# Output weights cast to bf16 during attention, the output projection ahead of the gate, and one transpose of 128x2048 per block of gate weights

**Profiler page.** One profiled execution on the slowest core, in us unless ns is written; L12 is line 12 of the kernel. 1 busy time (PEld: TensorE's weight loads), 2 busy tenths in 40 slices (PEclk: granted clock), 3 DMA queues, 4 the chain that ended last, 5 costly groups with the idle time before them and its releaser, 6 DMA issues.

```text
span 2944.0 us, 37256 instructions; the slowest of 8 cores (2867.0 to 2944.0 us)
## 1 busy us (share of the span) xinstructions
PE 2249.2 (76%) x12416; PEld 1129.6 (38%) x12416; DVE 1479.1 (50%) x3433; ACT 633.9 (22%) x1372; POOL 108.0 (4%) x202
## 2 busy tenths in 40 slices
PE   1665551399888877888878887169999899998997
PEld 1555551244343333333333333024443334433433
DVE  1444557510377766677777777232533425344341
ACT  0000000000365554455555555100000000000000
POOL 0000000000000000000000000000000000000000
PEclk8766765599999998899999999679999999999998
DMA  8222204464367768666676665798798987989973
GB/s 202 87 87 86 90 26 172 129 143 72 66 111 101 109 99 101 106 97 103 102 104 103 100 99 96 198 291 126 180 183 160 207 134 179 173 159 200 154 158 86
DMA packets 516011, 381.23 MB, mean 129 GB/s; under 512 B 454000, under 2 KB 455152, under 8 KB 502512
## 3 DMA queue, kind: packets, MB, share of 16 engines
q1 hardware_dynamic: 470864, 249.85, 43.1%
q0 software_dynamic: 22368, 87.04, 19.3%
q10 hardware_dynamic: 22592, 41.95, 4.8%
HBM read 314.77 MB, written 33.55 MB: 118 GB/s over the span
## 4 chain that ended last, share of the span: by engine, by line
PE 44%; DVE 19%; DMA 17%; SPq 12%; issue 6%; ACT 1%; DVEq 1%; ACTq 0%; POOL 0%; POOLq 0%
PE ps_c L1108 12%; PE ps_c L1089 6%; PE ps_cq L570 5%; PE ps_kv L450 5%; SPq L1063 4%; DMA wo_r<-wout_c 4%; DVE m_part L871 3%; SPq L1066 3%; SPq L1239 3%; DMA x_t<-x_own 3%; DMA PT<-P 3%; PE ps_o L762 3%; DMA out_own<-x_t 2%; DVE stats L399 2%; PE ps_p L704 2%
## 5 line engine op out<-in xcount | busy, mean ns | idle before, releaser
L1089 PE MATMUL ps_c<-wg_r,xnT 128*128 128x512 bf16 x2048 | 465.9, 391 | 110.2 <-DMA wg_r<-w_nat 106.7
L1108 PE MATMUL ps_c<-wo_r,oT 128*128 128x512 bf16 x2048 | 452.2, 383 | 27.8 <-DMA wo_r<-wout_c 23.8
L1170 DVE TENSOR_SCALAR w_nat<-q_st,sz_sb 128x128 bf16<-128x128 int32 x1024 | 266.9, 339 | 189.5 <-DMA wg_r<-w_nat 167.2
L1089 PEld LDWEIGHTS ps_c<-wg_r,xnT 128*128 128x128 bf16 x2048 | 203.1, 100 | 373.0 <-issue 148.5
L1108 PEld LDWEIGHTS ps_c<-wo_r,oT 128*128 128x128 bf16 x2048 | 200.4, 99 | 279.6 <-issue 47.0
L991 ACT ACTIVATE P<-ps_s,m_diag 128x256 bf16<-128x256 f32 (+3 forms) x256 | 203.6, 795 | 311.6 <-DVE m_diag L881 311.1
L762 PE MATMUL ps_o<-PT,vq 128*128 128x512 bf16 (+3 forms) x512 | 129.5, 407 | 137.4 <-DMA PT<-P 137.4
L731 PE MATMUL ps_s<-kn,qn 128*128 128x512 bf16 (+1 forms) x640 | 191.3, 364 | 50.0 <-ACT P L991 49.9
L881 DVE TENSOR_REDUCE m_diag<-ps_s 128x1 f32<-128x256 f32 (+3 forms) x256 | 211.2, 825 | 27.8 <-DVE ps_s L878 1.8
L1144 ACT ACTIVATE g_keep<-g_keep 128x512 f32<-128x512 f32 x64 | 39.9, 629 | 832.1 <-DVE g_keep L1191 831.9
L437 PE MATMUL ps_tA<-ident_bf_s,xnb 128*128 128x128 bf16 x512 | 59.1, 307 | 186.4 <-DVE xnb L408 184.0
(11 more groups left out here) (77 smaller groups left out, 2149.3 us busy)
## 6 DMA issues: line engine op xcount, KB each, us to landing
q_st<-q_c SPq DMA_DIRECT2D x64, 1024.0 KB, 7.4
xa<-x_full SPq DMA_DIRECT2D x16, 2048.0 KB, 7.7
wo_r<-wout_c POOLq DMA_DIRECT2D x64, 512.0 KB, 12.1
xaq<-x_own SPq DMA_DIRECT2D x8, 2048.0 KB, 8.0
x_t<-x_own ACTq DMA_DIRECT2D x64, 256.0 KB, 6.9
out_own<-x_t ACTq DMA_DIRECT2D x64, 256.0 KB, 6.4
wqd_cb<-wqd_t POOLq DMA_DIRECT2D x12, 1024.0 KB, 8.5
wqun<-wqun_t POOLq DMA_DIRECT2D x16, 768.0 KB, 14.1
```

What stands on the lines that cost most here:

```text
L1089: mm = pe.matmul(ps_c[rt][:], xnT[:, K * NT + rt * 128:K * NT + rt * 128 + 128], wg_r[b % 3][:, k * 512:k * 512 + 512], start=(K == 0), st ...
L1108: mm = pe.matmul(ps_c[rt][:], oT[:, K * NT + rt * 128:K * NT + rt * 128 + 128], wo_r[b % 3][:, k * 512:k * 512 + 512], start=(K == 0), sto ...
L1170: op = ve.tensor_scalar(out=w_nat[b % 2][:, w:w + 128], in0=q_st[b % 2][:, w:w + 128], scalar1=sz_sb[oc % 2][:, col:col + 1], scalar2=sz_s ...
```

**Timings so far.**

- median of 3 runs: 2948.26 us (2937.91 to 3028.77)
- profiled execution, its own time: 2945.53 us
- span of the slowest core, 3; of all cores: 2944.0 us; 2867.0 to 2944.0 us
- mean granted TensorE clock of core 3: 0.884 of full speed
- busy over the span: PE, DVE, ACT: 2249.2 us (76%), 1479.1 us (50%), 633.9 us (22%)
- DMA queue q0 (GpSimd's casting loads and stores): 87.04 MB, 19.3% of 16 engines' span
- window 900 to 1800 us (attention): PE busy, DMA share: 740.64 us of 900, 0.68
- window 1870 to 1990 us (into the last stage): PE busy, granted clock, DMA share: 51.28 us of 120, 0.69, 1.03
- window 2360 to 2480 us (last stage): PE busy, granted clock, DMA share: 109.12 us of 120, 0.96, 0.88
- last stage, busy: L1089 (gate), L1108 (projection) matmuls: 465.9 us, 452.2 us
- chain of waits, around the start of the last stage: last product of attention ends at 1867.69 us; the first gate matmul begins at 1957.44 us

**Reference program.**

```python
def reference(hidden_states, w_q_down, w_q_up_nope, w_q_up_rope, w_kv_down, w_k_rope,
              w_uk, w_uv, w_out, qweight, scales, scaled_zeros, bias):
    x = hidden_states                                   # (4, 2048, 4096) f32
    xn = layernorm(x)
    # attention, 32 heads of 128 + 64 rotary
    c_q, c_kv = xn @ w_q_down, xn @ w_kv_down           # 1536 and 512 wide
    scores = (q_nope . k_nope + rope(q) . rope(k)) / sqrt(192)
    out = softmax(causal(scores)) @ v                   # (4, 2048, 32*128)
    s = out @ w_out                                     # 4096 x 4096
    # gate: 4 bit integers (kept as int32), a scale and a zero per group of 128
    w = qweight * scales + scaled_zeros                 # (4096 out, 32, 128)
    g = silu(einsum('bsi,oi->bso', xn, w) + bias)
    return x + s * g
```

**Modification.** Five things change. (1) During the first 30 heads GpSimd also issues 64 DMAs that cast `wout_c` (f32) into a DRAM scratch `wo_scr` (bf16), two or three right behind each head's first store; the last stage then loads `wo_r` from `wo_scr` in bf16. (2) In each column block the projection comes first: ScalarE copies its result out of PSUM (`s_keep`, which frees the bank), and then the gate runs; the bias is added in PSUM, silu writes `g_t`, which frees the bank, and VectorE interleaves `add_bias` with `multiply`. (3) TensorE no longer waits for the last store before the last stage; the first two quarters of the heads, the first three projection blocks and the first gate blocks are loaded (the first two gate blocks dequantised too) near the end of attention, into memory that the up-projection weights have left. (4) A gate block is turned by one transpose of 128x2048 instead of four of 128x512. (5) For that `wg_r` is laid out with output tile outside and input block inside, and the gate's matmuls read their 512 moving columns as four runs of 128.

```diff
+    wo_scr = nc.dram_tensor("wo_scr", [8, 8, 128, 4, 512], BF16, kind="Internal").ap()
...
+        def after_projections(en):
+            en.wait_ge(p_mm, keys_kept(H - 1))
+            en.wait_ge(q1_mm, H)
...
+        def load_heads(en, q4):
+            en.dma_start(out=oT[q4][:].rearrange("p (j n) -> p j n", j=8),
+                         in_=oT_scr[q4 * 1024:q4 * 1024 + 1024, :].rearrange("(j p) n -> p j n", p=128)
+                         ).then_inc(or_ld[q4], 16)
...
+        def load_out_weights(en, b):
+            en.dma_start(out=wo_r[b % 3][:].rearrange("p (k n) -> p k n", k=4), in_=wo_scr[b // 8, b % 8]
+                         ).then_inc(wo_ld[b % 3], 16)
...
         # gpsimd, attention, for each head h
                 store(h, 0)
+                if h < 30:
+                    for b in range(64 * h // 30, 64 * (h + 1) // 30):
+                        gp.dma_start(out=wo_scr[b // 8, b % 8], in_=wout_c[b // 8, b % 8]).then_inc(wc_st, 16)
                 p = h // 2
                 if h % 2 == 0 and p + 2 < 16:
...
+                if h == H - 1:
+                    after_projections(gp)
+                    gp.wait_ge(wc_st, 16 * 64)
+                    for b in range(3):
+                        load_out_weights(gp, b)
...
         # vector, end of attention
+            for b in range(2):
+                dequantise(ve, b)
...
         # scalar, attention, for each head h
+                if h == H - 2:
+                    after_projections(ac)
+                    load_scales(ac, 0)
+                    load_ints(ac, 0)
+                    load_ints(ac, 1)
+                    for g in range(2):
+                        ac.wait_ge(o_st[g], 16 * 16)
+                    load_heads(ac, 0)
+                    load_heads(ac, 1)
...
         @blk.tensor
         def _(pe):
-            after_attention(pe)
+
+            pe.wait_ge(e_done, 12 * H)
+            pe.wait_ge(p_cp, keys_kept(H - 1))
+            pe.wait_ge(q1_cp, H)
             for oc in range(8):
...
+                for kb in range(8):
+                    b = oc * 8 + kb
+                    if oc == 0 and kb % 2 == 0:
+                        pe.wait_ge(xr_ld[kb // 2], 16)
+                    pe.wait_ge(wT_ld[b % 3], 16 * (b // 3 + 1))
+                    for rt in range(8):
+                        if kb == 0:
+                            pe.wait_ge(sp_cp, 8 * oc + rt + 1)
+                        for k in range(4):
+                            K = kb * 4 + k
+                            r0 = K % 8 * NT + rt * 128
+                            mm = pe.matmul(ps_c[rt][:].rearrange("p (o n) -> p o n", o=4),
+                                           xnT[K // 8][:, r0:r0 + 128],
+                                           wg_r[b % 3][:].rearrange("p (o k n) -> p o k n", o=4, k=4)[:, :, k, :],
+                                           start=(K == 0), stop=(K == 31))
...
         # scalar, last stage
+            load_heads(ac, 2)
+            load_heads(ac, 3)
             for q4 in range(4):
...
+                load_rows_T(ac, q4)
...
+                    ac.copy(s_keep[rt][:], ps_c[rt][:]).then_inc(sp_cp, 1)
...
-                    ac.activation(g_keep[rt][:], g_keep[rt][:], AF.Silu).then_inc(g_silu, 1)
+                    if i >= 2:
+                        ac.wait_ge(y_mul, i - 1)
+                    ac.activation(g_t[i % 2][:], ps_c[rt][:], AF.Silu).then_inc(g_silu, 1)
...
         # vector, last stage
             for oc in range(8):
...
+                for kb in range(3, 8):
+                    dequantise(ve, 8 * oc + kb)
+                add_bias(8 * oc)
+                for rt in range(1, 8):
+                    add_bias(8 * oc + rt)
+                    multiply(8 * oc + rt - 1)
+                multiply(8 * oc + 7)
                 for rt in range(8):
                     add_rows(8 * oc + rt)
...
         # sync, last stage
-                for ot in range(4):
-                    sp.dma_start_transpose(
-                        out=wg_r[b % 3][:].rearrange("p (k n) -> p k n", k=4)[:, :, ot * 128:ot * 128 + 128],
-                        in_=w_nat[b % 2][:, ot * 512:ot * 512 + 512]).then_inc(wT_ld[b % 3], 16)
...
+                sp.dma_start_transpose(out=wg_r[b % 3][:].rearrange("p (c n) -> p c n", c=16),
+                                       in_=w_nat[b % 2][:]).then_inc(wT_ld[b % 3], 16)
```

More of the change, by code:

```diff
@@ L183, in build_nc @@
         nc.const_aps.register(F32, -1.0, cf_sb[:, 4:5])
-        c_kvT = sb(es_att, "c_kvT", [128, 4 * SEQ], BF16)
-        c_qT = sb(es_att, "c_qT", [128, 12 * NT], BF16)
+        es_proj = top.enter_context(ExitStack())
+        c_kvT = sb(es_proj, "c_kvT", [128, 4 * SEQ], BF16, side="right")
+        c_qT = sb(es_proj, "c_qT", [128, 12 * NT], BF16, side="right")
         es_kr = ExitStack()
@@ L228, in build_nc @@
         es_xn.close()
+        wqun_bf = [sb(es_proj, f"wqun{i}", [128, 12 * 256], BF16, side="right") for i in range(2)]
+        wqur_bf = [sb(es_proj, f"wqur{i}", [128, 12 * 128], BF16, side="right") for i in range(2)]
+        wukT_bf = [sb(es_proj, f"wukT{i}", [128, 4 * 256], BF16, side="right") for i in range(2)]
+        wuvT_bf = [sb(es_proj, f"wuvT{i}", [128, 4 * 512], BF16, side="right") for i in range(2)]
         with ExitStack() as ph:
[L230 to L233, removed]
             qn = [sb(ph, f"qn{i}", [128, NT], BF16) for i in range(2)]
@@ L257, in build_nc @@
             ps_o = psum(ph, "ps_o", [128, 512], F32)
+        es_proj.close()
+        oT = [sb(top, f"oT{i}", [128, 8 * NT], BF16, side="right") for i in range(2)]
+        wo_r = [sb(top, f"wo_r{i}", [128, 4 * 512], BF16, side="right") for i in range(3)]
+        q_st = [sb(top, f"q_st{i}", [128, 4 * 512], I32, side="right") for i in range(2)]
+        w_nat = [sb(top, f"w_nat{i}", [128, 4 * 512], BF16, side="right") for i in range(2)]
+        sz_sb = [sb(top, f"sz_sb{i}", [128, 256], F32, side="right") for i in range(2)]
         es_att.close()
-        xnT = sb(top, "xnT", [128, 32 * NT], BF16)
-        oT = sb(top, "oT", [128, 32 * NT], BF16)
-        wo_r = [sb(top, f"wo_r{i}", [128, 4 * 512], BF16) for i in range(3)]
+        oT += [sb(top, f"oT{i}", [128, 8 * NT], BF16) for i in range(2, 4)]
+        xnT = [sb(top, f"xnT{i}", [128, 8 * NT], BF16) for i in range(4)]
         wg_r = [sb(top, f"wg_r{i}", [128, 4 * 512], BF16) for i in range(3)]
-        g_keep = [sb(top, f"g_keep{i}", [128, 512], F32) for i in range(8)]
-        bias_bc = [sb(top, f"bias_bc{i}", [128, 512], F32) for i in range(2)]
+        s_keep = [sb(top, f"s_keep{i}", [128, 512], F32) for i in range(8)]
+        g_t = [sb(top, f"g_t{i}", [128, 512], F32) for i in range(2)]
+        bias_bc = sb(top, "bias_bc", [128, 512], F32)
         x_t = [sb(top, f"x_t{i}", [128, 512], F32) for i in range(3)]
         ps_c = [top.enter_context(nc.psum_tensor(f"ps_c{i}", [128, 512], F32)) for i in range(8)]
-        q_st = [sb(top, f"q_st{i}", [128, 4 * 512], I32) for i in range(2)]
-        w_nat = [sb(top, f"w_nat{i}", [128, 4 * 512], BF16) for i in range(2)]
-        sz_sb = [sb(top, f"sz_sb{i}", [128, 256], F32) for i in range(2)]
         const_ld = sem("const_ld")
@@ L332, in build_nc @@
         o_st = [sem(f"o_st{i}") for i in range(2)]
+        wc_st = sem("wc_st")
+        or_ld = [sem(f"or_ld{i}") for i in range(4)]
         xr_ld = [sem(f"xr_ld{i}") for i in range(4)]
-        or_ld = [sem(f"or_ld{i}") for i in range(4)]
         wo_ld = [sem(f"wo_ld{i}") for i in range(3)]
@@ L342, in build_nc @@
         wT_ld = [sem(f"wT_ld{i}") for i in range(3)]
-        b_ld = [sem(f"b_ld{i}") for i in range(2)]
+        b_ld = sem("b_ld")
+        sp_mm = sem("sp_mm")
+        sp_cp = sem("sp_cp")
         gp_mm = sem("gp_mm")
@@ L346, in build_nc @@
         g_silu = sem("g_silu")
-        sp_mm = sem("sp_mm")
         y_mul = sem("y_mul")
@@ L587, in _, with load_ints, load_scales, load_rows_T @@
                          in_=xnT_own[:].rearrange("p (j n) -> p j n", j=32)).then_inc(xs_st, 16)
+        def after_projections(en):
+            en.wait_ge(p_mm, keys_kept(H - 1))
+            en.wait_ge(q1_mm, H)
+        def load_ints(en, b):
+            en.dma_start(out=q_st[b % 2][:].rearrange("p (t n) -> p t n", t=4), in_=q_c[b // 8, b % 8]
+                         ).then_inc(qs_ld[b % 2], 16)
+        def load_scales(en, oc):
+            en.dma_start(out=sz_sb[oc % 2][:], in_=sz_c[oc]).then_inc(sz_ld[oc % 2], 16)
+        def load_heads(en, q4):
+            en.dma_start(out=oT[q4][:].rearrange("p (j n) -> p j n", j=8),
+                         in_=oT_scr[q4 * 1024:q4 * 1024 + 1024, :].rearrange("(j p) n -> p j n", p=128)
+                         ).then_inc(or_ld[q4], 16)
+        def load_rows_T(en, q4):
+            en.dma_start(out=xnT[q4][:].rearrange("p (j n) -> p j n", j=8),
+                         in_=xn_scr[q4 * 1024:q4 * 1024 + 1024, :].rearrange("(j p) n -> p j n", p=128)
+                         ).then_inc(xr_ld[q4], 16)
```

(92 more changed lines are left out.)

17 lines of the change are left out of this document (removed).

**After the run.** New time over old: 1.0061, so slower.

| | before | after |
|---|---|---|
| median | 2950.31 us (20 runs beside it) | 2965.3 us (2941.74 to 3130.14, 20 runs) |
| ratio to before, 95% interval | | 1.0061 [1.0034, 1.0088] |
| span of the slowest core of the profile | 2944.0 us (core 3) | 2976.9 us (core 4) |
| mean span of the 8 cores | 2900.9 us | 2934.1 us |
| attention, first to last store of a product: slowest core; mean | 1052; 1020 us | 1191; 1160 us |

Some executions of either kernel show a lower granted clock on one half of the chip and take longer; the ratios, and the times given with the experiments, are those of the other executions. The kernel became slower by 0.6%. The last five rows are worked out from the traces of all eight cores, and they hold the whole story: on the mean of the cores attention grew by 140 us and the last stage shrank by 106 us.

What follows compares the result with a forecast made beforehand. TensorE was taken to set the pace in attention, idling in some heads for the transposes PT<-P. From 2948 us, +190 for casts in attention and -105 in the last stage gave 3033 us, range 2890 to 3110.

Steps and rivals of the forecast that it cites:

- the mechanism in attention: Attention: TensorE idles until transposes PT<-P land, 14 waits, 126.3 us; casts join the same GpSimd queue as the weight loads.
- a megabyte cast during a head costs about 7.7 us, with hardly any slack: Attention: price per megabyte from heads with and without a weight pair (10.9 / 1.41); about 260 us for 33.5 MB.
- a possible slack and a possibly cheaper copy: Attention: small bursts may fit slack and contiguous DRAM-to-DRAM copies may be cheaper, so +190 us was taken, not 260.
- the cores were taken to be alike: Attention: one timeline's head intervals, 28.5, 39.4 and 43.2 us, gave the cast price; no difference between cores was mentioned.
- the early loads: End of attention: fetching weights ahead counted only among the last stage's gains; no cost in attention was named.
- Forecast -105 us: Last stage: net change, -80 - 60 + 38, about -105 us.
- 80 us off the start: Start of last stage: most of 89.8 us between attention's last product and first gate matmul leaves the path, -80 us.
- 60 us off the other waits for weights: Last stage: about 60 us of other wg_r (47 us) and wo_r (23.8 us) waits go.
- the waits at the release of the banks behind silu: Last stage: added waits behind bias and silu on interleaved engines, 4 us for each of 7 column blocks, 28 us.
- the later quarters of the heads: Last stage: about 10 us added for these.
- one transpose in place of four as a gain: Last stage, gate blocks: one of the reasons given for about 60 us fewer weight waits; not sized apart.
- gate matmuls read four runs of 128: Last stage: matmuls with runs of 128 were taken at the same price as before.

**Why the prediction had the direction right and the size wrong.**

**The main cause.** The kernel is 0.6% slower because two large effects nearly cancel. The casts of the output weights, put into attention, hold up the DMA transposes of the probabilities on which TensorE waits, and attention grew from 1020 to 1160 us on the mean of the cores (TensorE's waits for those transposes from 109 to 237 us). The last stage shrank from 1072 to 966 us. In the profiled executions the mean span of a core and the slowest core's both rose by 33 us; the median time rose by 15. That the casts are the cause of the loss was shown from three sides: added alone to the old kernel they lengthened attention by 109 us and the last stage by 3; taken out of the new kernel, attention was back at 1036 us; moved into the first stage, they left attention at 1036 us and cost 39 us there, and the kernel took 2885.96 us, 1.6% less than before.

**Right: the mechanism in attention.** The prediction read, from the intervals between a head's first store and the next head's, that heads in which weights are loaded and cast are longer, because the transposes come late, and concluded that casts in the same queue would do the same. They do: with the casts alone added, the mean time from a transpose's issue to its landing rose from 4.5 to 5.6 us, and TensorE's waits for them by 103 us.

**Wrong: its price.** The step that failed is "a megabyte cast during a head costs about 7.7 us, with hardly any slack", which gave 260 us for 33.5 MB, cut to 190 for a possible slack and a possibly cheaper copy. The casts alone cost 109 us in the old kernel and 124 in the new one, 3.3 and 3.7 us a megabyte. The price is not a constant per megabyte: a head without weight loads took 28.7 us; with 1.12 MB of casts 31.4 (2.4 us a megabyte); with the same casts gathered in half as many heads, 2.24 MB each, 41.5 (5.7 us a megabyte, the second 1.12 MB costing 10.1 us). In a head without weight loads about a megabyte fits almost unseen, and what goes beyond it is paid. The old kernel showed only heads with 1.44 and 1.97 MB of weights, both beyond that, and a line through them from zero hid the slack. Spread over 30 heads, about half of the casts fell into heads that had the room, and lengthened them by 44 us in sum. That is half of the account. The other half of the casts fell into the heads that load weights and cost 65 us there, 4.1 us a megabyte. With the room used up by the weights, slack alone would have them cost 9 us a megabyte, as the second 1.12 MB did in an empty head; why they cost less stays open.

The Trainium skill ("DMA: Bandwidth & Descriptors", Queues, rings and completion order) says that each DMA engine takes its queues in turn, a packet at a time; by that rule a burst slows the transposes beside it instead of shutting them out. The trace of the old kernel with the casts added fits that: the median transpose of P landed 3.2 us after its issue, as without the casts, and none took over 26.2 us, where 23.6 was the longest before; the order of the packets itself no run here shows.

**Wrong: the cores were taken to be alike.** The price came from core 3, one of the odd cores, in which the loads of one pair of weights (1.44 MB) lengthened a head from 28.6 to 38.4 us; in the even cores of the same run it was 34.4 us, and their attention took 994 us against 1047. With the casts added to the old kernel, such heads take 40 us on both kinds, so the odd cores, the slowest before, lost 77 us, and the even ones 141. Why the two kinds differed before was not tried.

**Missing: the early loads.** Loading heads, gate integers and projection blocks during the last two heads was priced at nothing. It costs 16 us (1036 against 1020 us with no casts in attention): the interval from the first store of head 30 to that of head 31 rose from 29 to 41 us, 12 of the 16.

**Right in size by luck: the last stage.** Forecast -105 us, measured -106, but the parts don't match. The prediction took 80 us off the start, from 89.8 us that it saw between the last product of attention and the first gate matmul. That was misread: on that core TensorE began the gate's matmuls after 59.5 us, and the rest of the 89.8 held the matmuls of its first two blocks of weights and two short waits. It then took 60 us off the other waits for weights. Together that is 140 us, where TensorE had waited 130.5 us for gate and projection blocks in all. What the 106 us are made of, on the mean of the cores: the idle stretch ahead of the stage's first matmul, 56 us, is gone, since the projection now follows attention at once; idle time among the stage's matmuls fell from 81 to 44 us; the matmuls themselves took 899 us instead of 916, at a mean granted clock of 0.97 in the stage against 0.94, which the prediction did not count; and the end after the last matmul grew by 4 us. Of the waits, those for gate blocks fell from 111 us to 1, while those for projection blocks, which were to fall, rose from 17 to 27; the waits at the release of the banks behind silu, taken as 28 us, were 3.4 on the slowest core, with 10.6 more for ScalarE's copy, and no wait for the later quarters of the heads shows, where 10 us were taken.

One cause was missed: the casts ahead were not a bonus of this stage but its condition. With f32 loads the changed stage took 1156 us, 84 more than the old one; with bf16 loads in the old order the stage took 1023, 49 less than with f32; both together 966. The f32 loads kept the 16 DMA engines busy for 247 us in that stage, the bf16 loads for 127; with f32 TensorE waited 140 us for projection blocks, and up to 27.3 us at a time for ScalarE's copy, which stood in program order behind stores and loads of rows that were themselves waiting. In the new order these stores and loads share the projection's time with its weights; that this collision is the cause is argued from the code and the waits, and no run tried it apart.

**Wrong: one transpose in place of four as a gain.** With four transposes of 128x512 the changed kernel's last stage took 942 us, 24 less, and the whole 2939.86 us (0.9975 of before, where the change gave 1.0061). In the issuing queue the single transposes were cheaper, 5.1 us at the median against 4 x 1.4 and 404 us in sum against 486; but TensorE's waits for projection blocks were 16 us longer with them. That gate matmuls read four runs of 128 costs next to nothing in the rows, 379 ns at the median and 446.0 against 444.6 us in sum. No run tried the form of the transpose without the runs, and why projection blocks come later beside single transposes stays open.

So the sum with the terms as measured, from the slowest core's trace before and after: +140 us in attention, -97 in the last stage, and 10 us less ahead of attention, together +33, where the prediction had +190 and -105.

**What to carry to other kernels.**

Work moved off a crowded stage is paid where it lands: price it by what the receiving stage waits for, and prefer the stage whose waits are for something else. Here the same casts cost 124 us beside the transposes of attention and 39 us in the first stage, in which TensorE waits mostly for VectorE. A price read from two large bursts is no price for a small one; look for a burst small enough to fit, or assume slack until a row denies it. And a chain of waits may enter a stage after its first instruction: read the start of a stage from the engine's timeline.

When stages are reordered, ask which DMA streams now fall into the same phase, and which engine issues them: a compute instruction behind a waiting DMA issue on the same engine waits with it (ScalarE's copies here for 374.4 us, TensorE behind them for 61.5).

**What the runs showed of the hardware.**

- A DMA that reads f32 and casts to bf16 kept the engines busy about twice as long as one that reads bf16, for the same bytes landed: 247 against 127 us for 32.12 MB in the changed kernel's last stage.
- One DMA transpose of 128x2048 held the issuing queue for 5.1 us at the median, about as long as four of 128x512 (4 x 1.4 us), and landed after 7.2 us at the median against 5.8 for a short one (cores 4 and 0); the stage of 64 blocks was 24 us longer with the single ones.
- A burst of casts in a head of attention without weight loads cost 2.3 us for 1.05 MB and 11 us for 2.10 MB, while the median transpose beside it stayed at 3.2 us from issue to landing: few transposes pay the price.
- Even and odd cores of one run, with the same loads, paid differently for a burst of 1.44 MB in attention (heads of 34.4 and 38.4 us); why is open.
